# The high and low halves of the queries formed densely, then copied to their two places

**Profile.** The page is one execution under the profiler, slowest core; times in us unless marked ns, Lnnn a source line. Parts: engine busy times, 40 slices in busy tenths (PEclk is TensorE's granted clock), DMA queues, the critical chain, the costliest instruction groups (busy, mean ns, idle before and its releaser), DMA issues.

```text
span 483.2 us, 15844 instructions
## 1 busy us (share of the span) xinstructions
PE 432.3 (89%) x6346; PEld 241.3 (50%) x6346; DVE 344.7 (71%) x966; ACT 341.4 (71%) x450; POOL 191.9 (40%) x454
## 2 busy tenths in 40 slices
PE   0356888799999989999999999999999999999999
PEld 0233443445645545455455445544544545667775
DVE  1799999863368685898789478336657676858866
ACT  0164689799898797879888888999898985171010
POOL 4279648685264385535135125112102431212101
PEclk9999799999999999999999999999999999999999
DMA  7503122340201022301002003000000020000000
GB/s 184 160 1 45 45 51 46 45 94 4 47 12 36 3 48 46 37 21 45 3 14 45 3 9 51 3 3 7 7 4 13 3 45 14 2 3 1 12 1 11
DMA packets 43272, 14.73 MB, mean 30 GB/s; under 512 B 36280, under 2 KB 42560, under 8 KB 43200
## 3 DMA queue, kind: packets, MB, share of 16 engines
q1 hardware_dynamic: 39776, 11.05, 11.8%
q10 hardware_dynamic: 3424, 2.68, 2.0%
HBM read 4.15 MB, written 1.05 MB: 11 GB/s over the span
## 4 chain that ended last, share of the span: by engine, by line
PE 53%; DVE 18%; POOL 10%; ACT 9%; issue 9%; SPq 1%; DMA 1%; ACTq 0%; DVEq 0%; POOLq 0%
PE psum L1222 16%; ACT prob L1030 9%; PE psum L1193 7%; PE psum L1202 6%; PE psum L1329 5%; PE psum L1318 5%; PE psum L1187 4%; DVE early L1459 2%; DVE qe_g L1567 2%; PE psum L1288 1%; PE psum L1130 1%; POOL prob L946 1%; DVE early L1455 1%; DVE qe_l L1567 1%; POOL ny_l L905 1%
## 5 line engine op out<-in xcount | busy, mean ns | idle before, releaser
L1030 ACT ACTIVATE prob<-psum 128x1024 f32<-128x1024 f32 (+3 forms) x352 | 302.7, 941 | 51.9 <-PE psum L1193 50.7
L1222 PE MATMUL psum<-prob,V 128*32 128x256 f32 (+3 forms) x3040 | 169.0, 351 | 9.9 <-POOL prob L946 6.0
L1222 PEld LDWEIGHTS psum<-prob,V 128*32 128x32 f32 x3040 | 79.0, 111 | 65.1 <-issue 20.2
L1193 PE MATMUL psum<-qT,kT 32*128 32x256 f16 (+3 forms) x1520 | 83.3, 256 | 12.1 <-ACT prob L1030 6.5
L946 POOL TENSOR_SCALAR_AFFINE_SELECT prob<-prob 128x512 f32<-128x512 f32 x64 | 44.2, 709 | 61.2 <-ACT prob L1030 60.7
L1193 PEld LDWEIGHTS psum<-qT,kT 32*128 32x128 f16 x1520 | 29.6, 92 | 76.5 <-issue 36.4
L964 POOL TENSOR_SCALAR frs<-fmv 128x1 f32<-128x1 f32 x16 | 3.1, 194 | 95.6 <-DVE fmv L1712 95.5
L1693 DVE TENSOR_TENSOR early<-psum,oh 128x512 f32<-128x512 f32 x32 | 21.6, 686 | 26.5 <-PE psum L1329 26.4
L1202 PE MATMUL psum<-band,identb 128*128 128x320 bf16 x270 | 38.8, 299 | 0.0
L1329 PE MATMUL psum<-t2T,h1p 128*128 128x512 f16 x128 | 30.3, 380 | 1.1 <-ACT prob L1030 0.9
L1202 PEld LDWEIGHTS psum<-band,identb 128*128 128x128 bf16 x270 | 26.1, 98 | 9.8 <-issue 0.2
(11 more groups left out here) (233 smaller groups left out, 635.9 us busy)
## 6 DMA issues: line engine op xcount, KB each, us to landing
X<-in_L_attn_hidden_dram SPq DMA_DIRECT2D x8, 128.0 KB, 6.2
early<-in_L_ffn_expert_w_dram ACTq DMA_DIRECT2D x1, 1024.0 KB, 6.3
out_dram<-X SPq DMA_DIRECT2D x16, 64.0 KB, 1.5
rope<-in_rope_dram SPq DMA_DIRECT2D x1, 256.0 KB, 3.8
early<-in_L_ffn_shared_w_dram ACTq DMA_DIRECT2D x2, 128.0 KB, 9.6
qT<-qe_l SPq DMA_TRANSPOSE x14, 2.4
kT<-ke_g SPq DMA_TRANSPOSE x7, 2.9
qT<-qe_g SPq DMA_TRANSPOSE x7, 2.7
```

The source lines that it names most:

```text
L1030: act.activation(d, src, ACT.Exp, scale=float(HD) ** -0.5 * QSCALE ** -2).then_inc(exp_done, 1)
L1193: ins = pe.matmul(psum[:, at[m] + c:at[m] + c + w], kT[a][rows, t % kept[a], g, :], query_rows(a, b, g, rows, q, w), start=(a == G and k = ...
L1222: ins = pe.matmul(o[32 * m:32 * m + 32, at + q:at + q + w], V[a][:, t % kept[a], V_AT[g]:V_AT[g] + 32], prob[:, n % NP, m, c:c + w], start ...
```

**Timings so far.**

- median of 3 runs: 487.18 us (485.44 to 487.47)
- the profiled execution's own time: 485.25 us
- its span: 483.2 us
- PE busy: 432.3 us (89%)
- VectorE (DVE) busy: 344.7 us (71%), 966 instructions
- ScalarE (ACT) busy: 341.4 us (71%)
- GpSimd (POOL) busy: 191.9 us (40%)
- chain that ended last, by engine: PE 53%, DVE 18%, POOL 10%, ACT 9%, issue 9%

**Computes.**

```python
H, KVH, HD = 16, 4, 8
q = split_heads(x @ wq, H)
q, k = (rope(q, BASE), rope(k, BASE))
q, k = (qk_norm(q), qk_norm(k))
scores = jnp.einsum('bhqd,bhkd->bhqk', q, k) / np.sqrt(HD)
```

**Modification.** Before, for each of a block's two tiles, a cast wrote the high half into both of its places from a source read twice, and then a subtraction computed the low half in both of its places. Now a cast and a subtraction, each over both tiles, write the halves once and densely to a new tile `qd`; two copies from f16 to f16, each over both tiles, then put each half in its two places of `qe`.

```diff
@@ -660,6 +660,7 @@
         qe = two("qe", [P, 2, H, 4, HD], F16)
+        qd = two("qd", [P, 2, 2, P], F16)
         ke = two("ke", [P, 2, KVH, 4 * 2, 2, HD], F16)
@@ -1560,12 +1561,12 @@
                 link(dve.tensor_tensor(whole, qk[a][:, 0:n, 0:P].rearrange("p i (h d) -> p i h d", d=HD), y, ALU.mult))
-                for i in range(n):
-                    ins = dve.tensor_copy(qe[a][:, i, :, 0:2, :], whole[:, i].unsqueeze(2).broadcast_to([P, H, 2, HD]))
-                link(ins)
-                for i in range(n):
-                    ins = dve.tensor_tensor(qe[a][:, i, :, 2:4, :], whole[:, i].unsqueeze(2).broadcast_to([P, H, 2, HD]),
-                                            qe[a][:, i, :, 0:2, :], ALU.subtract)
+                hi, lo = [qd[a][:, k, 0:n] for k in range(2)]
+                link(dve.tensor_copy(hi, qn[a][:, 0:n, 0:P]))
+                link(dve.tensor_tensor(lo, qn[a][:, 0:n, 0:P], hi, ALU.subtract))
+                for k, half in enumerate((hi, lo)):
+                    ins = dve.tensor_copy(qe[a][:, 0:n, :, 2 * k:2 * k + 2, :].rearrange("p i h t d -> p (i h) t d"),
+                                          half.rearrange("p i (h d) -> p (i h) d", d=HD).unsqueeze(2).broadcast_to([P, n * H, 2, HD]))
                 ins.then_inc(part_ready[a], 1)
```

**After the run.** The edit saved 0.64% of the run time.

| | before | after |
|---|---|---|
| median | 487.06 us (4 runs, 485.44 to 487.47) | 483.80 us (4 runs, 483.05 to 483.98) |
| ratio | | 0.9936, 95% interval 0.9911 to 0.9961 |
| profiled execution, its span | 485.25 us, 483.2 us | 483.98 us, 482.2 us |
| VectorE busy | 344.7 us | 340.4 us |
| mean granted clock of TensorE in the profiled execution | 0.993 | 0.989 |

The kernel is 3.3 us (0.67%) faster. The two profiled executions are only 1.3 us apart, because the profiled one of before is among its fastest; the traces are therefore used for where time moves, and the repeated runs for how much. (One slip above: PE is at eight tenths, not nine, in the fortieth from 169 to 181 us.)

What follows compares the result with a forecast made beforehand. VectorE was taken to lead up to about 85 us and in the last front, PE and ScalarE later. Six splits at 0.45 us gave 2.7, taken as 2.5: 487.2 to 484.7, set at 484.6 us, range 481.8 to 487.8.

Steps and rivals of the forecast that it cites:

- splits cost VectorE far more than their operations take alone: Query split at L1564 and L1567: some 2.7 us behind its multiply, because GpSimd forms the keys' halves just then.
- only a minority of the splits counts: VectorE's split of the queries: some six or seven of the sixteen splits lie on the path.
- the keys' end caps what the queries can give: Early splits: GpSimd's L933 ends only 0.3 us before L1567, so the keys can limit the queries' gain.
- 0.5 us less a split, 8 us of VectorE in all: Each query split behind its multiply: 2.2 us in place of some 2.7, over all sixteen splits.
- The term for a copy: The two new f16 copies of 512 in a split: 0.5 us each, estimated from L1685's dense cast at 0.45.
- In the last front all of the gain counts: Last front: a split's whole gain shortens the kernel, since PE starts L1152 as the subtraction ends.
- Six times 0.45 us is 2.7 us: Splits on the path: six gains of 0.45 us make 2.7 us, of which 2.5 was let stand.
- what the early splits were to bring: Splits up to about 85 us: their gain counts while VectorE is the bottleneck, though the keys can cap it.
- The way to slower: Copies wait for GpSimd or delay it, 1.1 us each; split 0.5 us longer, L946's masks late: 489.5 us; over 0.5% slower: 0.13.

**Why the prediction was right in the total and wrong in its sum.**

The prediction was 484.6 us, 2.5 us less; measured were 483.80 us, 3.3 us less. The sign and the range held; the sum behind them did not.

**The main cause.** VectorE's last operation of a split used to be held by GpSimd's subtraction of the keys. In the four splits where GpSimd comes to the keys 1.1 to 1.3 us after the queries' start, because masks are still to be done (global blocks 3 and 6, local blocks 0 and 1), the dense form is through before that subtraction begins: 1.89 us behind the multiply in place of 3.03. With the dense form in only two of sixteen splits (global block 6, local block 0) the kernel took 484.79 us against 486.05, and in these four splits 484.23 against 486.52; in the other twelve it took 485.44 against 486.52. With the keys' subtraction taken out of both kernels, the old and the dense form took 478.25 and 478.84 us (4 runs each): no advantage was seen.

**What was right.** The prediction said that splits cost VectorE far more than their operations take alone because GpSimd forms the keys just then, that only a minority of the splits counts, and that the keys' end caps what the queries can give. All three hold; the cap is nearly total where queries and keys begin together (2.54 to 2.46 us behind the multiply).

**The step that failed: "0.5 us less a split, 8 us of VectorE in all".** It put 2.2 us, a sum of costs per operation (0.35 for the cast, 0.8 for the subtraction, 1.0 for two copies, 0.05 for a wait), in place of 2.7, as if GpSimd stretched each operation by a factor. Measured, the part behind the multiply fell by 0.22 us in the mean, from 2.50 to 2.28 (40.0 to 36.5 us over sixteen), VectorE's busy time by 4.3 us, and the gain is not even: 1.15 us in four splits, 0.08 in five, minus 0.4 to 0.7 in three. The dense form takes no less time where GpSimd forms no keys beside it: there the forms took 1.39 and 1.38 us (global block 5), and with the keys' subtraction left out 1.29 and 1.28 (local block 5). The term for a copy, 0.5 us, is near the mean, 0.56, and the price of hardly any single one: a copy took 0.27 to 0.29 us alone, 0.38 to 0.72 beside GpSimd's shorter operations, and 1.12 to 1.13 when the keys' subtraction held it.

**"In the last front all of the gain counts", at 0.45 us.** There is only 0.08 us to count there, since the first copy waits out the keys' subtraction.

**"Six times 0.45 us is 2.7 us."** The total came near by luck, for the 3.3 us are made up otherwise. Followed instruction by instruction in the two traces, VectorE of the changed kernel was 0.27 us ahead at the first split already, before the change could act, and still 0.26 us at local block 0's: of what the early splits were to bring, nothing was left there. The lead had gone by global block 3's split, behind the longer splits of global blocks 1 and 2, and came back behind it. Of the 1.15 us of each of the four splits, 0.3 were left behind global block 3 when local block 0's split began, 0.6 behind local block 0, and 0.6 behind global block 6. The rest goes where a following instruction is held in place of the split's last one (1.24 us at L1456 behind local block 0, in place of 0.72). Behind local block 1 nothing was left, since VectorE then waited 1.88 us for GpSimd in place of 0.64. So four splits leave some 1.5 us. The other twelve, dense alone, bring about 1 us (485.44 against 486.52), by the keys' earlier end as far as can be argued, a way that the sum did not have; and a part comes with the clock (below). The lines of the wait behind local block 1, on `Hn`, of the kernel before and of the changed one:

```profile
104.86 0.35 DVE L1500 TENSOR_SCALAR Hn<-X,mv_g,rs_g 128x128 f32<-128x128 f32 x1 [0.64 <-POOL rs_g L890]
```

```profile
104.06 0.35 DVE L1501 TENSOR_SCALAR Hn<-X,mv_g,rs_g 128x128 f32<-128x128 f32 x1 [1.88 <-POOL rs_g L891]
```

**The way to slower.** It was said that copies held by GpSimd might take 1.1 us each. The first copy did, in seven of sixteen splits, but one operation was held where one had been held before: the second copy took 0.28 us in five of the seven, and only three splits had a net loss of more than 0.1 us.

**A term that was not in the sum: the clock.** In 19 further runs of the kernel before the mean granted clock was 0.9863, and the time goes with it: 487.23 us at 0.982 (5 runs), 486.23 at 0.986 (8), 486.23 at 0.989 (4), 484.38 at 0.993 (2), about 0.9 us for each step of 0.0035. The four runs of the changed kernel were all at 0.989, three quarters of a step above the mean, so some 0.7 of the 3.3 us come with the clock, by estimate: the clocks of the four runs that gave 487.06 us are not on record, save 0.993 of the profiled one. At the same 0.989, twelve runs of before (of three series) had a mean of 485.95 us and the changed kernel 483.66: some 2.3 us are the change's own. Whether the form of the split raised the clock, or four runs fell so by chance, is open; the kernel with four dense splits had 0.9882 in the mean, the one with twelve 0.9863, and the one with two 0.9871 beside 0.9872 of before.

**What to carry to other kernels.**

Where VectorE and GpSimd work at the same time, don't cost an operation by a mean or a factor: lay both engines' rows beside each other and see whether one is held until the other's instruction ends. What shortens the work is then worth next to nothing if it still ends in the hold (here 0.08 us), and the hold itself if it slips out before (here 1.15 us). Count with the next instruction being held instead: of the 1.15 us, 0 to 0.6 were left.

**What the runs showed that had not been expected.**

- The f16 copy of 512 elements with each run of 8 read twice took 0.29 us where GpSimd did not hold it, and the one behind it 0.28 to 0.29, no more than the f32 to f16 cast of half as many (0.29 us). Beside GpSimd's subtraction of the keys it took 1.12 to 1.13 us, ending some 0.1 us after it.
- Not every VectorE operation is held. Behind local block 1 in the changed kernel, the sum `X<-psum,Hn`, with one input from PSUM, took its usual time in the middle of GpSimd's subtraction; the timeline of both engines:

```profile
100.79 1.27 POOL L934 TENSOR_TENSOR ke_l<-kn_l,ke_l 128x512 f16<-128x512 f32 x1
100.97 0.41 DVE L1587 TENSOR_TENSOR X<-psum,Hn 128x256 f32<-128x256 f32 x1
```

 The Trainium skill, page "SBUF — State Buffer", section "SBUF: two separate sides", says that VectorE and GpSimd share one pair of ports as an exclusive lock, which VectorE wants in its two-port modes or, against an operation of GpSimd that reads SBUF, for two inputs from SBUF, and that the loser blocks for the other's whole instruction. Beside the keys' operations the trace agrees for VectorE: 1.37 us in place of 0.42 for the subtraction with two SBUF inputs, 1.12 in place of 0.29 for the copy, 0.41 for the sum with a PSUM input. It does not agree everywhere. In global block 5 of the changed kernel a subtraction with two SBUF inputs took its usual 0.42 us in the middle of an operation of GpSimd that reads 2 elements of a partition:

```profile
181.93 0.74 POOL L961 TENSOR_TENSOR frs<-frs,mhalf 128x2 f32<-128x2 f32 x1
182.16 0.42 DVE L1566 TENSOR_TENSOR qd_g<-sinp_g,qd_g 128x256 f16<-128x256 f32 x1
```

 And where GpSimd's subtraction began just behind a copy of 0.27 us (87.75 us, above), it took 1.27 us in place of 1.16 to 1.20, so that a block for the whole copy is not seen. No run here shows the port itself.
- TensorE's granted clock falls in this kernel for short stretches: in the changed kernel's profiled execution it was at half (the 1.2 GHz level) for 3.4 us at 47.7, at 54.5 and at 177.4 us, in that of before once, for 6.8 us at 47.0. The stretch at 177.4, in the busy middle, went with about 1.0 us: the same VectorE instructions ran 0.9 us ahead of before at 177 to 182 us, and 0.1 us behind it at 187 to 191 us. That the clock alone did it is not shown.
